# Weight preparation moved from a block of its own into the attention steps of a decoder layer

**Profiler page.** How to read it: one execution, slowest core, us unless ns; L and a number is a source line. 1 busy time by engine, 2 the same in 40 slices (tenths; PEclk the granted TensorE clock), 3 DMA queues, 4 the chain that set the end, 5 groups by cost and what they waited for, 6 DMA issues and landing times.

```text
span 2744.3 us, 32949 instructions
## 1 busy us (share of the span) xinstructions
PE 2592.1 (94%) x11584; PEld 2173.3 (79%) x11584; DVE 1986.0 (72%) x2689; ACT 1362.9 (50%) x1716; POOL 404.6 (15%) x277
## 2 busy tenths in 40 slices
PE   2999999999999995799999999999999889999998
PEld 1788888888888884588888887888888668888886
DVE  6688888888888885355555556987777776666664
ACT  2355555555555544333333336988888712222222
POOL 2000000000000000000000002322222143333332
PEclk7899999999999997899999999999999989999999
DMA  5102111111122111655555447776677554455552
GB/s 206 47 26 98 61 61 69 61 61 61 67 90 80 61 54 46 207 193 188 188 188 183 168 155 268 282 271 252 254 260 258 213 223 199 199 208 206 217 220 104
DMA packets 146960, 429.24 MB, mean 156 GB/s; under 512 B 74848, under 2 KB 83296, under 8 KB 106592
## 3 DMA queue, kind: packets, MB, share of 16 engines
q1 hardware_dynamic: 144176, 408.72, 40.9%
q10 hardware_dynamic: 2736, 19.92, 1.8%
HBM read 234.62 MB, written 177.21 MB: 150 GB/s over the span
## 4 chain that ended last, share of the span: by engine, by line
PE 55%; DMA 2%; issue 1%; DVE 1%; ACT 1%; POOL 0%; SPq 0%; POOLq 0%; DVEq 0%; ACTq 0%
PE ff_ps L1759 12%; PE ff_ps L1761 12%; PE ff_ps L1760 12%; PE ff_ps L1811 6%; PE ff_ps L1813 6%; PE ff_ps L1812 6%; DMA ff_raw<-x_rows 0%; PE ff_ps L1769 0%; DMA ff_gs<-gate_ints 0%; DMA ff_q<-x_ints 0%; DMA ff_raw<-gate_products 0%; DMA up_products<-ff_group 0%; ACT ff_up_abs L1285 0%; DVE ff_lo L1703 0%; DMA gate_products<-ff_group 0%
## 5 line engine op out<-in xcount | busy, mean ns | idle before, releaser
L1759 PE MATMUL ff_ps<-ff_hi,ff_wh 128*128 128x512 f32 x1536 | 601.4, 392 | 43.7 <-DVE ff_lo L1473 40.3
L1760 PE MATMUL ff_ps<-ff_lo,ff_wh 128*128 128x512 f32 x1536 | 599.7, 390 | 0.0
L1761 PE MATMUL ff_ps<-ff_hi,ff_wl 128*128 128x512 f32 x1536 | 599.6, 390 | 0.0
L1296 ACT ACTIVATE ff_group<-ff_ps,ff_scales 128x512 f32<-128x512 f32 x384 | 258.2, 687 | 317.2 <-PE ff_ps L1761 305.8
L1759 PEld LDWEIGHTS ff_ps<-ff_hi,ff_wh 128*128 128x128 f32 x1536 | 289.7, 189 | 104.3 <-DVE ff_lo L1473 40.6
L1761 PEld LDWEIGHTS ff_ps<-ff_hi,ff_wl 128*128 128x128 f32 x1536 | 289.7, 189 | 60.4
L1760 PEld LDWEIGHTS ff_ps<-ff_lo,ff_wh 128*128 128x128 f32 x1536 | 289.9, 189 | 59.9
L1811 PE MATMUL ff_ps<-ff_wh,ff_hi 128*128 128x512 f32 x768 | 299.6, 390 | 25.1 <-DVE ff_lo L1697 23.7
L1812 PE MATMUL ff_ps<-ff_wl,ff_hi 128*128 128x512 f32 x768 | 299.2, 390 | 0.0
L1813 PE MATMUL ff_ps<-ff_wh,ff_lo 128*128 128x512 f32 x768 | 299.2, 390 | 0.0
L1487 DVE TENSOR_REDUCE ff_gate_max<-ff_group 128x2048 f32 (+1 forms) x48 | 109.7, 2286 | 208.3 <-ACT ff_group L1296 208.3
(11 more groups left out here) (204 smaller groups left out, 5039.1 us busy)
## 6 DMA issues: line engine op xcount, KB each, us to landing
gate_products<-ff_group SPq DMA_DIRECT2D x48, 1024.0 KB, 4.0
ff_raw<-gate_products SPq DMA_DIRECT2D x48, 1024.0 KB, 5.6
up_products<-ff_group SPq DMA_DIRECT2D x48, 1024.0 KB, 4.3
ff_raw<-up_products SPq DMA_DIRECT2D x48, 1024.0 KB, 9.2
gate_ints<-ff_gs SPq DMA_DIRECT2D x48, 512.0 KB, 2.6
ff_gs<-gate_ints SPq DMA_DIRECT2D x48, 512.0 KB, 9.9
xt_raw<-in_xT SPq DMA_DIRECT2D x64, 256.0 KB, 2.8
csq<-in_ctx_rows SPq DMA_DIRECT2D x16, 1024.0 KB, 6.8
```

What stands on the lines that cost most here:

```text
L1296: act.activation(group[:, g, m * T:(m + 1) * T], out_ps[(GM * g + m) % 6][:], ACT.Copy, scale=s_x).then_inc(evacuated, 1)
L1759: pe.matmul(o, wh[:, m, k], hi[:, par, k], start=(k == 0), stop=False)
L1760: pe.matmul(o, wh[:, m, k], lo[:, par, k], start=False, stop=False)
L1761: mm = pe.matmul(o, wl[:, m, k], hi[:, par, k], start=False, stop=(k == KC - 1))
```

**Starting point.**

- median of 3 runs: 2744.77 us (2744.38 to 2745.86)
- the profiled execution's own time: 2746.06 us
- its span in the trace: 2744.3 us
- PE (matmul) busy: 2592.1 us, 94%
- DVE (VectorE) busy: 1986.0 us, 72%
- ACT (ScalarE) busy: 1362.9 us, 50%
- POOL (GpSimd) busy: 404.6 us, 15%

**Computes.**

```python
def reference(x, ctx_1024, Wqkv, Wout, Wgate, bgate, decay_param, w_gate, w_up, w_down):
    # x, ctx_1024: (16, 512, 512); Wqkv: (1536, 512); w_gate, w_up: (1536, 512)
    def attn(x):
        q, k, v = split_heads(x @ Wqkv.T)                # 16 heads
        q, k = elu(q) + 1, elu(k) + 1
        decay = sigmoid(decay_param)
        kv, ksum = decay_scan(k * v, decay), decay_scan(k, decay)   # along the rows
        out = q * kv / clip(sum(q * ksum, -1), 1e-6)
        g = sigmoid(out @ Wgate.T + bgate)
        return (g * out + (1 - g) * v) @ Wout.T
    def lpbq_dequant(w):                                 # blocks of 32 along the input
        s = max(abs(w), per block of 32) / 7
        return clip(round(w / s), -8, 7) * s
    def ffn(x):                                          # act_qdq: 16-bit rounding by the tensor's maximum
        x = act_qdq(x)
        up = act_qdq(x @ lpbq_dequant(w_up).T)
        gate = act_qdq(x @ lpbq_dequant(w_gate).T)
        gate = act_qdq(gate * fixed_qdq_u16(sigmoid(gate)))
        return act_qdq(gate * up) @ lpbq_dequant(w_down).T
    x = layernorm(x + attn(x))
    x = layernorm(x + x * decayed_sum(ctx_1024 ** 2, 0.9))   # along the batch axis
    return layernorm(x + ffn(x))
```

**Modification.** The preparation block and its barrier are gone. The qkv weights come in four chunks of output columns, each split just ahead of the qkv tile that uses it in step 0; gate and output weights are split between the tiles of step 0, and buffers of later use hold the raw chunks, so that the first context and row loads wait for the last split. The three groups of gate weights are quantised on VectorE, one each in steps 14, 15 and 16 (the multiplication by the inverse scale was on GpSimd), with scales and rounding at two places of the step. All 12 tiles are transposed in step 16, into banks that are free there, and copied by ScalarE and stored. In step 16 the maximum of the rows of the step before comes behind the low halves of the mixed rows. The feed-forward phase is unchanged.

```diff
-def prepare_weights(nc, w_attn, w_ffn, w_ffn_t, wah, wal):
...
+def attention_phase(nc, xT, x, ctx_in, b_gate, decay_in, w_qkv, w_go, w_ffn, w_ffn_t, x2_dram, amax_x2):
...
+        wah = sb("wah", [P, KC, 5, T], F32R)
+        wal = sb("wal", [P, KC, 5, T], F32R)
...
+        with ExitStack() as shared:
+            last_group = shared.enter_context(nc.sbuf_tensor("last_group", [P, 2, WG, T], F32))
...
+        with ExitStack() as shared:
+            first_chunks = shared.enter_context(nc.sbuf_tensor("first_chunks", [P, 2, KC, 3, P], F32))
...
+        w_new = sb("w_new", [P, WG, T])
+        blk_scale = sb("blk_scale", [P, WG * NQB])
+        blk_inv = sb("blk_inv", [P, WG * NQB])
...
+        stage_qkv = [first_chunks[:, 0], first_chunks[:, 1], chunk(csq[:, 0]), chunk(v_sb[:, 1])]
+        stage_go = [xrow[:], csq[:, 1]]
+        group_raw = [w_new[:], v_sb[:, 0], last_group[:, 0]]
+        group_out = [last_group[:, 1], phi[:].rearrange("p a b t -> p (a b) t"), qks[:]]
...
+        turn_banks = [qk_ps[0][:, 0], qk_ps[0][:, 1], qk_ps[1][:, 0], qk_ps[1][:, 1], v_ps[1][:], v_ps[0][:]]
...
                 def step(s, par, front, back, nxt):
                     if front:
                         sp.dma_start(csq[:, 1 - par], ctx_in[s]).then_inc(ctx_landed, 16)
+                    if isinstance(s, int) and s == NB - 1:
+                        sp.wait_ge(mixed, KC * (NB - 1))
+                        sp.dma_start(group_raw[1], w_ffn[1]).then_inc(group_in[1], 16)
+                        sp.wait_ge(v_ready, KC * NB)
+                        sp.dma_start(group_raw[2], w_ffn[2]).then_inc(group_in[2], 16)
                     if nxt:
...
+                    if not front:
+                        for g in range(2):
+                            sp.wait_ge(w_copied, WG * (g + 1))
+                            sp.dma_start(w_ffn_t[g], group_out[g]).then_inc(w_stored, 16)
                     if back:
                         sp.wait_ge(norm_ready[1], TT * s)
                         sp.dma_start(x2_dram[s - 1], xrow[:]).then_inc(x2_stored, 16)
...
+                    if not front:
+                        sp.wait_ge(w_copied, WG * NG)
+                        sp.dma_start(w_ffn_t[2], group_out[2]).then_inc(w_stored, 16)
+                load_xt(0, 0)
+                load_xt(0, 1)
+                load_w(0)
+                sp.dma_start(half_bg[:], b_gate).then_inc(small_in, 16)
+                sp.dma_start(dtmp[:], decay_in).then_inc(small_in, 16)
+                load_xt(0, 2)
+                load_xt(0, 3)
+                for i in range(1, KC + 2):
+                    load_w(i)
+                load_xt(1, 0)
+                load_xt(1, 1)
+                sp.wait_ge(wal_ready, KC + 2)
+                sp.dma_start(csq[:, 1], ctx_in[0]).then_inc(ctx_landed, 16)
+                sp.dma_start(xrow[:], x[0]).then_inc(xrow_in, 16)
+                load_xt(1, 2)
+                load_xt(1, 3)
+                sp.dma_start(w_new[:], w_ffn[0]).then_inc(group_in[0], 16)
...
+                sp.wait_ge(w_stored, 16 * NG)
...
+                def weights_high(i):
+                    act.wait_ge(w_in[i], 16)
+                    if i < KC:
+                        act.activation(wah[:, :, 0:3, i * P:(i + 1) * P], stage_qkv[i], ACT.Copy).then_inc(wah_ready, 1)
+                    else:
+                        act.activation(wah[:, :, i - 1], stage_go[i - KC], ACT.Copy).then_inc(wah_ready, 1)
+                def copy_turned(tiles):
+                    for n in tiles:
+                        act.wait_ge(w_turned, n + 1)
+                        act.activation(group_out[n // WG][:, n % WG], turn_banks[n % 6], ACT.Copy).then_inc(w_copied, 1)
...
+                    if front and not back:
+                        weights_high(KC)
+                    if not front:
+                        copy_turned((0, 1))
                     if back:
                         gate_tanh(s, 0)
...
                         gate_tanh(s, 2)
+                    if not front:
+                        copy_turned((2, 3))
+                    if back:
                         gate_tanh(s, 3)
...
+                    if not front:
+                        copy_turned(range(4, 8))
                     if front:
                         front_tile(s, 1, par)
+                        if not back:
+                            weights_high(KC + 1)
                         front_tile(s, 2, par)
...
+                    if not front:
+                        copy_turned(range(8, 12))
...
+                split_x(0, (0, 1))
+                weights_high(0)
+                split_x(0, (2, 3))
+                weights_high(1)
+                weights_high(2)
+                act.wait_ge(small_in, 32)
+                act.activation(dtmp2[:], dtmp[:], ACT.Tanh, scale=0.5).then_inc(const_act, 1)
+                act.wait_ge(const_dve, 1)
+                weights_high(3)
...
+                def weights_low(i):
+                    dve.wait_ge(wah_ready, i + 1)
+                    if i < KC:
+                        cols = slice(i * P, (i + 1) * P)
+                        dve.tensor_tensor(wal[:, :, 0:3, cols], stage_qkv[i], wah[:, :, 0:3, cols].bitcast(F32),
+                                          ALU.subtract).then_inc(wal_ready, 1)
+                    else:
+                        dve.tensor_tensor(wal[:, :, i - 1], stage_go[i - KC], wah[:, :, i - 1].bitcast(F32),
+                                          ALU.subtract).then_inc(wal_ready, 1)
+                def group_scales(g):
+                    dve.wait_ge(group_in[g], 16)
+                    wait(dve, deq_ready, g)
+                    block_scales(dve, group_raw[g], blk_scale[:], blk_scale[:], blk_inv[:], max_ready, scale_ready, inv_ready, g + 1)
+                    dve.wait_ge(inv_ready, g + 1)
+                    dve.tensor_tensor(quant_blocks(group_raw[g]), quant_blocks(group_raw[g]), per_block(blk_inv[:]),
+                                      ALU.mult).then_inc(ratio_ready, 1)
+                def group_quantized(g):
+                    dve.wait_ge(ratio_ready, g + 1)
+                    quantized(dve, group_raw[g], group_raw[g], blk_scale[:], int_ready, deq_ready, g + 1)
...
+                def step(s, par, front, back, nxt, due=True, group=None):
...
-                    if due:
+                    if due and front:
                         largest(s - 1)
                     if back:
                         for m in range(KC):
...
                         dve.wait_ge(ml_ready, KC * s)
+                    if due and not front:
+                        largest(s - 1)
                     if front:
                         front_product(s, 0)
+                        if not back:
+                            weights_low(KC)
                         front_scans(s, 1, par)
                         front_product(s, 1)
+                        if not back:
+                            weights_low(KC + 1)
                     if back:
                         carried_sums(s, par)
+                    if group is not None:
+                        group_scales(group)
                     if front:
...
                         first_residual(s, 1)
+                    if group is not None:
+                        group_quantized(group)
                     if front:
...
-                split_x(0)
+                split_x(0, (0, 1))
+                weights_low(0)
+                split_x(0, (2, 3))
+                weights_low(1)
+                weights_low(2)
+                dve.wait_ge(small_in, 32)
...
+                weights_low(3)
...
+                step(NB - 2, 0, True, True, True, group=0)
+                step(NB - 1, 1, True, True, False, group=1)
+                step(NB, 0, False, True, False, group=2)
...
-                pe.wait_ge(const_pool, NPOOL)
-                pe.wait_ge(const_dve, 8)
...
+                    if isinstance(b, int) and b == 0:
+                        pe.wait_ge(wal_ready, c + 1)
...
+                def turn_weights(tiles):
+                    for n in tiles:
+                        if n % WG == 0:
+                            pe.wait_ge(deq_ready, n // WG + 1)
+                        if n >= 6:
+                            pe.wait_ge(w_copied, n - 5)
+                        elif n == 2:
+                            pe.wait_ge(o_ready, KC * NB)
+                        for k in range(KC):
+                            cols = slice(k * P, (k + 1) * P)
+                            mm = pe.transpose(turn_banks[n % 6][:, cols], group_raw[n // WG][:, n % WG, cols], ident_f)
+                        mm.then_inc(w_turned, 1)
                 def step(s, front, back):
                     if front:
                         qkv(s, 0)
+                    if not front:
+                        turn_weights(range(0, 6))
                     if back:
                         gate(s)
+                    if not front:
```

(120 more changed lines are left out.)

**Estimate beforehand.** TensorE was taken to set the pace between the attention phase's ends, busy all 61.0 us of a step (VectorE 53.6). Gaining 53 us and giving back 23 made 30 us faster: 2715 us, range 2704 to 2727.

**Effect.** The edit saved 1.0% of the run time.

| | before | after |
|---|---|---|
| median | 2745.32 us (4 runs, 2744.38 to 2746.35) | 2716.02 us (4 runs, 2714.61 to 2723.09) |
| ratio | | 0.9899, 95% interval 0.9884 to 0.9913 |
| span of the profiled execution | 2744.3 us | 2714.0 us |
| PE, DVE, ACT busy | 2592.1, 1986.0, 1362.9 us | 2597.3, 1991.1, 1361.2 us |

The account below looks back on a forecast made before the run.

Parts of the forecast that it names:

- The start: Ahead of the attention phase: first qkv matmul at an estimated 12 us instead of 64.56, 53 us gained.
- the last store: End of the attention phase: the store of turned weights stands behind that of the rows, 3 us given back.
- steps 14 and 15: Quantisation on VectorE stands ahead of work the denominators and their transposition wait for: 6 us a step, 12 given back.
- The other way: Whole kernel: all moved work lies in the open, 56 us against 53, time 2748 us; chance of slower 0.02.
- Step 0: VectorE splits two more matrices, mostly in its waits, and the context load waits for the last split: 3 us given back.
- That VectorE's amount would set these steps: In steps 14 and 15, VectorE's 53.6 us and about 9 more make 62.6, more than TensorE's 61.
- Step 16: Scales of 5.5 us fall in VectorE's 3.15 idle before the first residual; 12 tiles to turn and copy: 5 us given back.

**Why the prediction was right in the sum and wrong in some of its terms.**

The forecast was 2715 us in a range of 2704 to 2727, and the kernel took 2716.02. Its sum, 30 us faster, was made of five terms; at the first matmul of the feed-forward phase the lead measured 28.7 us. The main cause of the gain is that no preparation block stands ahead of the first qkv matmul any more: it starts at 12.34 us in place of 64.56, and those 52.2 us are only partly given back. The start and the last store were right; what steps 14 and 15 cost was forecast 8 us too small, and what steps 0 and 16 cost 2 and 5 us too large, so that these errors nearly cancelled. The closeness of the sum is luck: 23 us were to be given back and 23.5 were, but at other places. The other way that the forecast named, that all of the moved work, 56 us, lies in the open, did not come.

- **The start: forecast 53, measured 52.2.** The reasoning held: the matmul needs the first rows and one chunk split, and came at 12.34 us against an estimate of 12.
- **Step 0: forecast 3 given back, measured 0.7** (the lead is 51.5 us at the first root of step 1). The two more splits on VectorE went into its waits for qkv tiles, and the late context load cost little.
- **Steps 14 and 15: forecast 6 each, measured 9.7 and 10.6.** This is the step that failed. The forecast counted the waits behind VectorE's longer list, and its 6 us, which no sum led to, fit them: with the first wait of step 15 filled with idle matmuls, so that the clock stayed up, the step was 67.40 us long, 5.9 more than a step without quantisation (61.46). What it left out is TensorE's clock. Behind a wait of 3.69 us in step 14 the granted clock fell from 1.00 to 0.52 for 14 us, about the lower of its two levels (1.2 GHz), and the 128x512 matmuls there started 0.43 us apart where it had been 0.23 to 0.24. That cost step 14 the other 6 us: from the wait to the turning of the reciprocals, the starts of the first and the last matmul lie 16.2 us apart, and those of the same work at full clock, in the step with the filled wait, 10.3 us. Filling the wait gave step 15 4.7 us back and not 6, as a wait of 1.72 us for the reciprocals then came up. The Trainium skill's page "TensorE: Matmul & The Clock Gate", section "Part 1: The HAM clock gate", says that the clock follows how busy the array has been and drops to 1.2 GHz when it idles; this trace agrees (1.00 to 0.52 behind the idle 3.69 us), and so does the filled wait (1.00 throughout).
- **That VectorE's amount would set these steps** (53.6 us busy and 9 more make 62.6, over TensorE's 61) was the weaker part of that argument. In step 14 VectorE was busy for 62.0 of 71.2 us and idled for the rest; it was the place of the work, ahead of the product that the denominators need, that made TensorE wait. With that work left out both steps went back to 61.5 us.
- **Step 16: forecast 5 given back, measured a gain of 0.4.** Two things help there that the forecast did not count. TensorE transposes just where it waited 4.8 us for the low halves before, and the gate matmuls behind come at full pace (0.39 us each from the third one on, where the first eight took 0.5 to 0.8 before); sixteen transposes took 1.9 us there at a granted clock of 1.00, and not the 3.64 us of the old block, where the clock was 0.52. And with the maximum moved behind the low halves of the mixed rows the wait ahead of the projection fell from 6.1 to 4.0 us, so that the projection starts 3.2 us earlier in the step. Of these 3.2 us 2.8 are lost again. The scales of the third group went into the idle 3.15 us ahead of the first residual, but they take 5.3, and TensorE waited 2.29 us for that residual. Leaving all the quantisation out shortened step 16 by only 1.4 us, because the residual then waited for the load of its rows, which is issued behind the maximum: by moving the maximum the change delayed that load too.
- **The last store: forecast 3, measured 2.7.** From the store of the rows to the first load of the next phase it is 7.8 us in place of 5.1. The last turned weights are stored between the two; that they are the cause is read from the order of the queue, as no run leaves that store out.

The two halves of the change paid very differently. The quantisation held the old block for 16.8 us (left out of it, the first matmul came at 47.75 us and the kernel took 2729.27 us). In the steps its VectorE work costs 21.2 us by the first feed-forward matmul (1089.52 against 1068.34 us with it left out; 2716.02 against 2696.64 us in time), and the late store 2.7. So the profit comes from the rest of the block: the first rows and one chunk are now loaded and split first, without the gate weights' loads, the whole matrices and a barrier ahead of them, and what is left to split costs 0.7 us where it now stands. How much of it each of these brought was not measured. The quantisation had to go along for the block to vanish, but where it was put it costs more than it had. Another place for it was not tried.

**What to carry to other kernels.**

Work moved into a loop that another engine paces was not free here, though the busy times left room, because it stood ahead of a result that this engine takes next. So ask which result that is, and try the work behind it (which no run here did). Price a wait of TensorE by the clock behind it as well: the step with 3.7 us of waiting became 9.7 us longer here. And a sum that comes out right says little about its terms; landmarks that both traces share (here one root per step) show each term alone.

**What the hardware showed that was not expected.**

The clock did not fall behind every wait: behind waits of 3.69, 3.80 and 2.73 us it was at about half, behind waits of 2.29 and 1.72 us it stayed at 1.00. What TensorE did before these waits differs too, so they give no limit. The same 16-column matmuls of the denominators ran at full clock when the wait ahead of them was filled, so they are not what brings it down.

In the kernel before, a subtraction of 128x2048 on VectorE that GpSimd's multiplication ran beside took 4.32 us, one without it 2.28, and the multiplication by the scales took 5.60 and 2.29 us.

```profile
8.90 3.64 POOL L164 TENSOR_TENSOR w_int<-w_raw,blk_inv 128x2048 f32<-128x2048 f32 x1 [7.11 <-DVE blk_inv L89]
10.37 4.32 DVE L171 TENSOR_TENSOR wal<-wa_stage,wah 128x2048 fp32r<-128x2048 f32 x1 [1.55 <-ACT wah L213]
...
17.78 4.49 POOL L164 TENSOR_TENSOR w_int<-w_raw,blk_inv 128x2048 f32<-128x2048 f32 x1 [5.24 <-DVE blk_inv L89]
...
18.82 5.60 DVE L96 TENSOR_TENSOR w_deq<-w_int,blk_scale 128x2048 f32<-128x2048 f32 x1
```

The Trainium skill's page "SBUF — State Buffer", section "SBUF: two separate sides", says that these two engines share a pair of ports that one of them holds for a whole instruction; the traces agree (both slow instructions end 2.15 us behind GpSimd's, near the 2.3 us that they take alone, and it is 2.29 us for each multiplication in the kernel after, where GpSimd has no part in it). The loads are not the reason: with the quantisation left out of the old block, the subtraction took 2.29 us at 10.46 us, while the DMA engines were as busy. The sharing is one reason why the quantisation held the old block so long; what it alone cost was not measured.
